# Value, bias and one-hot products on other row tiles and banks, and a new order, in an audio-tower kernel

## What was changed

- `value`: before, a chunk takes 24 products on two row tiles of 64, each with its own sequence's tokens against a weight of 64 rows and 66 columns; now `w_value` is stored as two blocks on a diagonal (128 rows, 132 columns), and one product serves both sequences of a pair, 12 a chunk. `val` has its axes in another order.
- `bias`: one fp32 product of 64 rows and 512 columns becomes two, on row tiles of 32, with 256 columns each, into two banks.
- `alike`: the four row tiles of 32 wrote pair by pair into the same two banks, tile p waiting for tile p-1. Now even tiles write to one bank and odd ones to the other; tiles 0 and 1 wait for nothing, 2 waits for 0 and 3 for 1.
- GpSimd's `norm` jobs are split into `norm` (the power) and `xn` (the product), which the plan can place apart; both stay on GpSimd.
- The two sort groups scatter into an `xs_sorted` buffer each, and both are zeroed at the start (24 stores of 256 KB where there were 12), so group 1's scatter no longer waits for group 0's strip loads. The sizes of the groups stay 8 and 8.
- All due times, some durations and the shared offsets of the plan are new, so every engine's order is new.

```diff
-GROUPS = 2
-BLOCKS = 384
+GROUP_SIZES = (8, 8)
+BLOCKS_OF = [-(-((n * SEQS * LEN - PATTERNS) // ROWS + PATTERNS) // (4 * STRIP)) * 4 * STRIP for n in GROUP_SIZES]
...
-    ("POOL norm1", 3.06, 0, 41.4, "DVE squared1", "PE turn1 1"),
+    ("POOL norm1", 1.81, 0, -328.3, "DVE squared1", "POOL xn1 1"),
+    ("POOL xn1", 1.16, 0, -124.8, "POOL norm1", "PE turn1 1"),
...
-FRONT_EACH, BACK_FROM, BACK_EACH = 136.77, 1084.7, 189.29
+FRONT_EACH, BACK_FROM, BACK_EACH = 38.44, 513.9, 93.59
...
-        xs_dram = dram("xs_sorted", (ROWS * BLOCKS, CH), BF16)
+        xs_dram = [dram(f"xs_sorted{i}", (ROWS * BLOCKS, CH), BF16) for i in (0, 1)]
...
-                for k in range(STRIPS):
-                    sp.dma_start(xs_dram.rearrange("(p n) c -> p (n c)", p=P)[:, k * STRIP * P:(k + 1) * STRIP * P], strip_xt[0][:, :])\
-                        .then_inc(xs_zeroed, 16)
+                for i in (0, 1):
+                    for k in range(BLOCKS // (4 * STRIP)):
+                        sp.dma_start(xs_dram[i].rearrange("(p n) c -> p (n c)", p=P)[:, k * STRIP * P:(k + 1) * STRIP * P], strip_xt[0][:, :])\
+                            .then_inc(xs_zeroed[i], 16)
...
                     for p in range(PAIRS):
                         r = slice(32 * p, 32 * p + 2 * DIGIT)
-                        if p:
-                            pe.wait_ge(alike_pair, (PAIRS - 1) * c + p)
+                        if p >= 2:
+                            pe.wait_ge(alike_pair, 2 * c + p - 1)
                         for h in (0, 1):
-                            mm = pe.matmul(ps("alike", c)[0:LEN, h, cols(p)], onehots_t[r, c, h, :], onehots_t[r, c, h, :],
-                                           start=False, stop=(p == PAIRS - 1))
-                        if p < PAIRS - 1:
+                            mm = pe.matmul(ps("alike", c)[0:LEN, p % 2, cols(2 * h + p // 2)], onehots_t[r, c, h, :], onehots_t[r, c, h, :],
+                                           start=False, stop=(p >= 2 and h == 1))
+                        if p < 2:
                             mm.then_inc(alike_pair, 1)
...
-                    for p in range(PAIRS):
-                        for part, w in (("hi", hi), ("hi", lo), ("lo", hi)):
-                            for h in (0, 1):
-                                mm = pe.matmul(at[:, h, p, :], norm[3][part][rows(h), cols(p)], w("w_value")[rows(h), :],
-                                               start=False, stop=(p == PAIRS - 1 and part == "lo"))
+                        for q in (0, 1):
+                            for part, w in (("hi", hi), ("hi", lo), ("lo", hi)):
+                                mm = pe.matmul(ps("value", c)[0:LEN, b, q * 2 * SUMMED_EVEN:(q + 1) * 2 * SUMMED_EVEN],
+                                               norm[3][part][:, cols(2 * b + q)], w("w_value"), start=False, stop=(q == 1 and part == "lo"))
...
-                    pe.matmul(ps("bias", c)[0:LEN, 0, :], gate_t[0:SEQS * EXPERTS, :], par("b_down")[0:SEQS * EXPERTS, :],
-                              start=True, stop=True).then_inc(fills("bias", c), 1)
+                    n = PAIRS * EXPERTS
+                    for b in (0, 1):
+                        mm = pe.matmul(ps("bias", c)[0:LEN, b, 0:PAIRS * CH], gate_t[b * n:(b + 1) * n, :],
+                                       par("b_down")[b * n:(b + 1) * n, b * PAIRS * CH:(b + 1) * PAIRS * CH], start=True, stop=True)
+                    mm.then_inc(fills("bias", c), 1)
...
+                elif name in ("xn1", "xn2", "xn3", "xn4"):
+                    scaled(pool, int(name[2]), c)
```

More of the change, by code:

```diff
@@ L35 @@
 GATE_AT = 1e-7
-GROUPS = 2
-GROUP_CHUNKS = CHUNKS // GROUPS
-GROUP_SEQS = BATCH // GROUPS
+GROUP_SIZES = (8, 8)
+GROUPS = len(GROUP_SIZES)
+GROUP_AT = [sum(GROUP_SIZES[:g]) for g in range(GROUPS + 1)]
+GROUP_OF = [g for g, n in enumerate(GROUP_SIZES) for _ in range(n)]
 PATTERNS = 1 << EXPERTS
 ROWS = 64
-BLOCKS = 384
-assert (GROUP_SEQS * LEN - PATTERNS) // ROWS + PATTERNS <= BLOCKS
+STRIP = 8
+BLOCKS_OF = [-(-((n * SEQS * LEN - PATTERNS) // ROWS + PATTERNS) // (4 * STRIP)) * 4 * STRIP for n in GROUP_SIZES]
+STRIPS_OF = [n // (4 * STRIP) for n in BLOCKS_OF]
+STRIP_AT = [sum(STRIPS_OF[:g]) for g in range(GROUPS + 1)]
+STRIP_OF = [(g, j) for g, n in enumerate(STRIPS_OF) for j in range(n)]
+BLOCKS = max(BLOCKS_OF)
 HALF_BLOCKS = BLOCKS // 2
-JS = BLOCKS // 4
-STRIP = 8
-STRIPS = JS // STRIP
 TABLE_OUTS = 4
@@ L53 @@
 DIGIT = 16
-RUNS = GROUP_SEQS // PAIRS
-SLOT_JOBS = GROUP_CHUNKS
+RUNS = 2 * max(GROUP_SIZES)
 FRONT = (
[L63 to L71, removed]
[9 rows of a table removed]
[L81 to L84, removed]
[11 rows of a table removed]
[L96 to L104, removed]
@@ new lines @@
+    ("SP load_x", 0.1, 3.0, -577.9, "", "ACT frames_hi 2, POOL frames_lo 2"),
+    ("ACT frames_hi", 1.04, 0, 676.6, "SP load_x", "PE conv 2"),
+    ("POOL frames_lo", 2.41, 0, 669.0, "ACT frames_hi", ""),
+    ("PE conv", 6.76, 0, 223.4, "POOL frames_lo", ""),
+    ("ACT odd", 1.04, 0, 749.9, "PE conv", "DVE conv 1"),
+    ("DVE conv", 1.35, 0, -538.5, "ACT odd", "PE turn 1"),
+    ("PE turn", 0.7, 0, -8.1, "DVE conv", ""),
+    ("ACT turn", 0.58, 0, -18.6, "PE turn", "DVE y 2"),
+    ("DVE norm1", 1.59, 0, 694.5, "ACT turn", "POOL xn1 1"),
[10 rows of a table added]
@@ new lines @@
+    ("ACT delta", 2.15, 0, 1797.7, "PE delta", "DVE scan 1"),
+    ("PE b", 1.04, 0, -635.7, "DVE turn1", ""),
+    ("DVE b", 1.2, 0, 215.2, "PE b, ACT x", ""),
+    ("DVE scan", 3.51, 0, 315.1, "DVE b, ACT delta", "PE y 1"),
[12 rows of a table added]
+    ("ACT signs", 0.64, 0, 734.3, "POOL xn2", ""),
+    ("PE gates", 1.32, 0, -531.0, "DVE turn2", ""),
+    ("DVE gates", 1.51, 0, -154.8, "PE gates", ""),
+    ("PE code", 0.73, 0, 61.2, "DVE gates", ""),
+    ("ACT code", 0.55, 0, 889.6, "PE code", ""),
+    ("PE alike", 1.79, 0, -300.5, "ACT code", ""),
@@ L105 @@
+    ("ACT alike", 0.97, 0, 755.2, "PE alike", "PE rank 1"),
+    ("PE rank", 0.8, 0, -888.5, "ACT alike", ""),
+    ("ACT rank", 0.2, 0, 692.6, "PE rank", ""),
 )
 BACK = (
[L107 to L110, removed]
[8 rows of a table removed]
-    ("ACT enc", 1.04, 0, 748.4, "PE enc", "PE phase 1"),
-    ("PE phase", 1.33, 0, -1034.1, "ACT enc", ""),
@@ L121 @@
[L121 to L129, removed]
@@ L158 @@
[L158 to L161, removed]
+    ("SP load_h2", 0.1, 2.5, -185.8, "", "DVE h3 2"),
+    ("POOL gather0", 5.26, 2.0, 73.1, "", "POOL ysum 2"),
+    ("POOL gather1", 5.26, 2.0, -558.7, "POOL gather0", ""),
+    ("POOL ysum", 1.21, 0, -324.4, "POOL gather0, POOL gather1", "DVE h3 1"),
[9 rows of a table added]
@@ new lines @@
+    ("ACT enc", 1.04, 0, 695.8, "PE enc", "PE phase 1"),
+    ("PE phase", 1.33, 0, -685.9, "ACT enc", ""),
+    ("ACT phase", 1.2, 0, 367.2, "PE phase", "ACT sin 1"),
+    ("PE value", 1.42, 0, 206.6, "DVE turn3", ""),
+    ("ACT value", 0.6, 0, 455.1, "PE value", "PE attend 1"),
+    ("DVE fold", 1.28, 0, 198.5, "ACT phase", ""),
+    ("ACT sin", 2.45, 0, -465.2, "DVE fold", "PE score 1"),
+    ("PE score", 1.29, 0, 199.3, "ACT sin", ""),
+    ("DVE score", 1.14, 0, 105.3, "PE score", "PE attend 1"),
@@ new lines @@
+    ("PE attend", 2.32, 0, 108.8, "DVE score, ACT value", ""),
+    ("DVE attend", 1.99, 0, -227.5, "PE attend", "DVE bias 2, POOL xn4 1"),
+    ("ACT squares4", 0.64, 0, 378.8, "DVE attend", "DVE squared4 1"),
[13 rows of a table added]
+    ("ACT logits_t", 0.66, 0, -190.0, "PE logits_t", "PE logits 1"),
+    ("PE logits", 1.27, 0, -931.0, "ACT logits_t", ""),
+    ("DVE logits", 1.94, 0, -1449.5, "PE logits", "DVE down3 1"),
+    ("ACT zth", 0.27, 0, -153.6, "DVE logits", ""),
+    ("DVE prob", 2.09, 0, 709.5, "ACT zth", "PE turn_gate 1"),
[8 rows of a table added]
@@ L162 @@
+    ("PE turn_gate", 0.33, 0, 413.6, "DVE prob", ""),
+    ("ACT turn_gate", 0.27, 0, 577.6, "PE turn_gate", "PE bias 1"),
+    ("PE bias", 0.8, 0, -775.7, "ACT turn_gate", ""),
+    ("DVE bias", 0.69, 0, 518.2, "PE bias", "POOL h5 1"),
+    ("POOL h5", 1.31, 0, 169.2, "DVE bias, DVE down3", "SP store_out 2"),
+    ("SP store_out", 0.1, 3.0, 749.4, "POOL h5", ""),
 )
 SORT = (
-    ("DVE sums", 0.69, 0, 832.6, "", ""),
-    ("PE totals", 0.48, 0, -1713.2, "DVE sums", ""),
-    ("DVE totals", 1.29, 0, 41.0, "PE totals", ""),
@@ L167 @@
[L167 to L172, removed]
+    ("DVE sums", 0.72, 0, 802.5, "", ""),
+    ("PE totals", 0.73, 0, -522.3, "DVE sums", ""),
+    ("DVE totals", 1.12, 0, -1005.0, "PE totals", ""),
+    ("PE cross", 0.52, 0, -1064.6, "DVE totals", ""),
@@ L173 @@
+    ("DVE cross", 4.19, 0, -20.8, "PE cross", ""),
+    ("PE columns", 1.17, 0, -141.1, "DVE cross", ""),
+    ("DVE columns", 1.06, 0, -936.0, "PE columns", ""),
+    ("PE block_gates", 0.92, 0, -340.4, "DVE columns", ""),
+    ("ACT block_gates", 0.5, 0, 1011.9, "PE block_gates", ""),
 )
 TABLE_STEP = (
-    ("PE table", 0.67, 0, 822.4, "", ""),
-    ("ACT table", 0.8, 0, -500.2, "PE table", ""),
+    ("PE table", 0.65, 0, -97.6, "", ""),
```

(114 more changed lines are left out.)

116 lines of the change are left out of this document (50 added, 66 removed), and 97 rows, old and new, of tables (BACK, FRONT).

## What the kernel has to compute

```python
h = _L0_tok_ref(x, ...)                                # convolution, relu
h = h + _L0_attn_ref(_layernorm(h), ...)               # selective scan
h = h + _L0_ffn_ref(_layernorm(h), ...)                # 8 gates pick and sum experts of signs: 256 patterns
h = h + _L1_attn_ref(_layernorm(h), ...)               # below
h = h + _L1_ffn_ref(_layernorm(h), ...)                # below

def _L1_attn_ref(x, ...):
    ...
    value = jnp.einsum('bld,ed->ble', x, vw) + vb
    ...
    return retrieved / norm

def _L1_ffn_ref(x, ...):
    H = jax.nn.gelu(xf @ W1 + b1, approximate=False)
    probs = jax.nn.softmax((H @ Wg + bg) / TEMP, axis=-1)
    assign = jnp.argmax(probs, axis=-1)
    for e in range(Wd.shape[0]):
        y = H @ Wd[e] + bd[e]
        sel = (assign == e)[:, None]
        out = out + jnp.where(sel, probs[:, e:e + 1] * y, 0.0)
```

## The kernel as it stood

| what | value |
|---|---|
| median of 3 runs (lowest to highest) | 965.69 us (964.54 to 966.54) |
| profiled execution, its time | 962.65 us |
| profiled execution, its span | 960.8 us |
| PE busy | 807.1 us (84%) |
| VectorE (DVE) busy | 619.6 us (64%) |
| GpSimd (POOL) busy | 530.4 us (55%) |
| ScalarE (ACT) busy | 470.8 us (49%) |
| PE busy in 700 to 800 us | 95.94 of 100 us |
| PE busy in 400 to 450 us | 28.14 of 50 us |

### Profiler output for the unedited kernel

How to read it: one execution, slowest core, us unless ns; L and a number is a source line. 1 busy time by engine, 2 the same in 40 slices (tenths; PEclk the granted TensorE clock), 3 DMA queues, 4 the chain that set the end, 5 groups by cost and what they waited for, 6 DMA issues and landing times. The chain is left out here.

```text
span 960.8 us, 16047 instructions
## 1 busy us (share of the span) xinstructions
PE 807.1 (84%) x5868; PEld 610.3 (64%) x5868; DVE 619.6 (64%) x1223; ACT 470.8 (49%) x646; POOL 530.4 (55%) x449
## 2 busy tenths in 40 slices
PE   4878999995889898565957788889999999999985
PEld 3755777784667677445645566656767766666653
DVE  4767787887455324446343535698867888887754
ACT  2444566642335667133733466845554565554520
POOL 5614345447888802778788886865556555322120
PEclk9967899975675677555686969898888899998988
DMA  5251112110000145101000453111001001000000
GB/s 208 83 183 32 42 33 64 32 33 18 20 20 20 45 108 141 49 10 31 11 20 11 104 135 91 26 26 26 18 14 26 24 24 25 11 12 11 11 10 11
DMA packets 27565, 43.67 MB, mean 45 GB/s; under 512 B 7640, under 2 KB 11608, under 8 KB 27336
## 3 DMA queue, kind: packets, MB, share of 16 engines
q1 hardware_dynamic: 19296, 38.77, 13.5%
q0 software_dynamic: 8192, 3.88, 2.5%
HBM read 23.38 MB, written 19.22 MB: 44 GB/s over the span
## 5 line engine op out<-in xcount | busy, mean ns | idle before, releaser
L1503 POOL DMA_INDIRECT yg<-y_sorted,place x128 | 136.1, 1063 | 45.3 <-issue 35.5
L1494 POOL DMA_INDIRECT xs_sorted<-xs,place x128 | 134.7, 1052 | 44.7 <-issue 37.4
L887 PE MATMUL slot<-w_hi,frames_or_hid_hi 128*117 128x512 f32 x256 | 105.6, 413 | 1.2 <-DVE picked L1280 1.2
L1276 DVE COPY_PREDICATED slot<-expert_bit,slot 117x512 f32<-117x512 int32 (+2 forms) x192 | 90.4, 471 | 23.6 <-PE slot L887 19.1
L887 PE MATMUL slot<-w_lo,frames_or_hid_hi 128*117 128x512 f32 x256 | 103.0, 402 | 0.0
L887 PE MATMUL slot<-w_hi,frames_or_hid_lo 128*117 128x512 f32 x256 | 102.5, 401 | 0.0
L1463 POOL TENSOR_TENSOR rstd_b<-ss_b,power 117x8 f32<-117x8 f32 x32 | 54.4, 1700 | 83.9 <-DVE ss_b L1111 80.6
L1463 POOL TENSOR_TENSOR rstd_a<-ss_a,power 117x8 f32<-117x8 f32 x32 | 53.0, 1655 | 76.5 <-DVE ss_a L1111 76.3
L1518 POOL TENSOR_TENSOR h<-h_bias,picked 117x512 f32<-117x512 f32 x16 | 22.4, 1402 | 123.1 <-DVE h_bias L1388 123.1
L694 PE MATMUL slot<-frames_or_hid_hi,taps_hi 128*128 128x472 f32 x128 | 53.3, 417 | 15.5 <-POOL frames_or_hid_lo L1478 13.5
L1052 ACT ACTIVATE frames_or_hid<-slot,kept 128x936 f32<-128x936 f32 x32 | 33.0, 1031 | 67.3 <-PE slot L682 67.3
(11 more groups left out here) (213 smaller groups left out, 2133.1 us busy)
## 6 DMA issues: line engine op xcount, KB each, us to landing
frames_or_hid<-x_dram SPq DMA_DIRECT2D x16, 500.0 KB, 3.6
staged<-xs_sorted SPq DMA_DIRECT2D x48, 128.0 KB
y_sorted<-staged SPq DMA_DIRECT2D x48, 128.0 KB
h_kept<-h SPq DMA_DIRECT2D x16, 234.0 KB
h<-h_kept SPq DMA_DIRECT2D x16, 234.0 KB
out_dram<-h SPq DMA_DIRECT2D x16, 234.0 KB
xs_sorted<-strip_xt SPq DMA_DIRECT2D x12, 256.0 KB, 4.2
xs_sorted<-xs,place POOLq DMA_INDIRECT x128, 2.2
```

The lines of the kernel that those rows point to most:

```text
L887: mm = pe.matmul(ps(name, c)[0:LEN, i, :], tokens[:, k, s % 2, cols(s // 2)], w("w_down")[:, down], start=(n == 0), stop=(n == 5))
L1276: dve.copy_predicated(pairs[:, :, :, 0, :], mask, pairs[:, :, :, 1 << k, :]).then_inc(select_dve, 1)
L1494: pool.indirect_dma_start(xs_dram, bass.IndirectOffsetOnAxis(place[0:LEN, q:q + 1], 0), xs[g][0:LEN, k * SEQS + 2 * p + h, :], None).then_ ...
L1503: pool.indirect_dma_start(yg[c % 2][0:LEN, 2 * p + half_, :], None, y_dram[g], bass.IndirectOffsetOnAxis(place[0:LEN, q:q + 1], 0)).then_i ...
```

## Timing with the edit

Faster: a run takes 2.8% less time than it did.

The changed kernel took 937.48 us (median of 4 executions, 936.56 to 943.48) against 966.12 us for the kernel before beside it: a ratio of 0.9717 with a 95% interval of 0.9674 to 0.9759. Run again later, beside the second set of experiments and on their chip, it took 935.79 us (6 executions, 929.34 to 942.67), ratio 0.9741 (0.9684 to 0.9797). So it is faster by 25 to 29 us, or 2.6 to 2.8%. Ratios here leave out executions that ran long at a lower granted clock, so a ratio and a quotient of medians can differ.

The account below looks back on a forecast made before the run. TensorE was taken to bound the kernel over most of its length; about 26 us of its work saved, some four fifths in full stretches, would take off about 20 us, with the order 5 us either way: 948 us, range 926 to 968.

Parts of the forecast that it names:

- TensorE bounds the full stretches and the middle is bound by other engines: TensorE busy 97.36 and 95.94 of 100 us in front and back stretches, only 28.14 of 50 around the sort.
- Value products, 0.6 to 1.0 us a chunk: Value products with bias, put at 2.31 us a chunk: half the number, twice the columns, saves 0.6 to 1.0 us.
- Bias products, 0.4 to 0.5 us: Bias products, 1.10 us a chunk: half the columns on two row tiles side by side saves 0.4 to 0.5 us.
- one-hots, 0.3 to 0.5: One-hot products, 1.42 us a chunk in four waiting steps: two banks make it two steps, saving 0.3 to 0.5 us.
- the 26 of the prediction: TensorE work saved over 16 chunks: 0.8, 0.45 and 0.4 us a chunk times 16, about 26 us.
- About 20 us come off if the order stays as good: Some four fifths of about 26 us saved on TensorE falls in full stretches, so about 20 us come off.
- The order, 5 us either way: Split normalisation and second scatter buffer give the plan more freedom around TensorE's waits, worth perhaps 5 us either way.
- the cheaper products don't shorten the waits for the second normalisation: TensorE's waits from 200 to 600 us, 19.9 us for this normalisation, come from other engines' small jobs and stay.
- The feared way to a slower kernel: Fronts placed ahead of backs leave less TensorE work around the sort; 30 us more idle there gives about 975 us.

## Review

### Why the prediction was right, and where its steps missed

The prediction was 948 us with a range of 926 to 968 and a chance of 0.78 of a gain; the median was 937.5. The direction was right. That the time came so near was partly luck, as the size was made up otherwise than the sum had it and a clock that moves the time by 20 us and more was not in it.

The main cause of the measured gain is that the back of the program, twelve chunks from about 640 us on, runs in 280.8 us where it took 315.4. In the profiled executions the gain lies in ten chunks, from the fourth to the fourteenth, 272.3 us before and 237.2 after (the last two take 43.1 and 43.5), and it has three parts. With the order alone new, TensorE is idle for 0.51 us in a chunk at full clock where it was idle for 1.99, about 15 us in ten. The cheaper products make a chunk shorter by 0.85 us, from 24.61 to 23.76, about 8 us. The rest, about 12 us, is the granted clock: it fell to half six times in these ten chunks and now falls in none of them. From 700 to 900 us its mean rose from 0.94 to 0.99, with TensorE busy for 191 us before and 195 after. About 8 us are given back by arriving there later.

*TensorE bounds the full stretches and the middle is bound by other engines.* That held. From 400 to 500 us TensorE is busy for 64 us in place of 70, and all of the gain lies in the full stretch at the end.

*Value products, 0.6 to 1.0 us a chunk.* This term was mis-sized. It was set against 2.31 us, taken as the products with their bias; that row holds the products alone, at a granted clock of 0.60 and then 0.50. At full clock the old form takes 1.35 us, or 1.71 with its bias products, and the new one 1.43 with them: 0.28 us saved. Twelve products of 132 columns on all rows start every 0.10 us, and twelve pairs of 66-column products on two row tiles also start every 0.10 us, so two row tiles already gave what the joint product gives; the small rest is in the bias products, which take up 0.36 us of the old form and 0.11 of the new.

*Bias products, 0.4 to 0.5 us; one-hots, 0.3 to 0.5.* Bias gave about 0.4 (1.10 us to 0.69; from start to the next product's start, 1.01 to 0.62). The one-hots gave more than was said, 1.42 to 0.72 us: with two banks the four dependent steps became two in time as well as in number. The Trainium skill, "TensorEngine Tiling (Array Packing)", section "Gotcha 1: PSUM Pressure", says that different row tiles can't write to one PSUM bank at the same time and go to different ones. The trace fits it, 1.42 us with all four in the same two banks, one after the other, and 0.72 with neighbours in different ones; no run here lets two row tiles write to one bank at once. The three together are 0.28 + 0.40 + 0.70 = 1.4 us a chunk, 22 us in 16 chunks, against the 26 of the prediction.

*About 20 us come off if the order stays as good.* What the products are worth depends on the order. With the new products in the old order the kernel took 963.4 us against 966.2, ratio 1.001 (0.9973 to 1.0047), so there the step is wrong: 16.7 us of TensorE's busy time went, and it was 5.8 us ahead at the fourth chunk of the back, but then the granted clock fell in every chunk in place of six of ten and TensorE's idle time grew by 5.5 us. In the new order the three products are worth about 2%, as much as was said: 958.4 us without them and 936 to 937 with them.

*The order, 5 us either way.* With the order alone new, the kernel took 958.4 us, ratio 0.9938 (0.9881 to 0.9994), about 6 us. That small sum is of two large terms: in the profiled executions it arrives 21.8 us later at the fourth chunk of the back and runs the next twelve 28.4 us faster. That the cheaper products don't shorten the waits for the second normalisation held: in the old order these went from 19.9 to 24.9 us with the new products, between 200 and 600 us. The split of the normalisation and the second scatter buffer are part of the new order, and no run takes them apart from it.

*The feared way to a slower kernel: TensorE idle for 30 us more around the sort.* It did not happen. Up to the fourth chunk of the back TensorE was idle for 125.2 us before, 127.9 with the order alone new, and 136.5 in the changed kernel. With the order alone new the delay came another way: TensorE was busy for 19.0 us more with about as many products, at a granted clock of 0.52 in place of 0.64 from 400 to 500 us.

*What was missing altogether is the granted clock.* The prediction took each row at its face and had no term for it. With the value products alone put back, 0.28 us a chunk more, the kernel took 964.6 us: all of the gain gone. With value and bias both put back, more work still, it took 945.05 us. In the profile of the first the clock fell in eight of ten chunks, at 3.07 us a fall; in that of the second it fell once and stayed full from 700 to 900 us. The falls came behind a stretch of mostly small products, with TensorE idle for no more than 0.53 us at a time. The Trainium skill, "TensorE: Matmul & The Clock Gate", section "HAM oscillation — how this bites in real kernels", puts such falls down to idle gaps of TensorE; this trace has falls to half clock with TensorE busy for 196.4 of 200 us, and here the measurement decides. The same page, section "A second HAM failure mode: psum-queue depth-cycling", tells of a clock that swings when the engine idles for very short times between groups of products. That is nearer to what is seen, though the falls begin behind a 0.53 us gap which the undisturbed kernels have too.

*What stays open.* Which content or timing tips the clock isn't settled. It isn't the amount of work: the changed kernel (23.76 us a chunk) and the one with value and bias back (24.62) keep it, the one with the value products back (24.20) loses it, and with the bias products alone put back (24.16) the same program took 938 us in one execution and 962 in another. It isn't the small products by themselves either, as the changed kernel has them too. Falls, once begun, mostly come again at the same job of the next chunks, 27.3 us apart in two different kernels; why is not shown. The three parts of the gain above are counted in one profiled execution of each kernel, and the kernel before alone ranged from 953 us at a mean granted clock of 0.831 to 973 at 0.805, so the clock's part can be larger or smaller in others.

### What to carry to other kernels

Read the granted clock beside each duration before using it: a row taken at half clock overstates what a change saves. Where TensorE bounds a loop and its clock falls in it, compare the loop's period with and without a fall; a few tenths of a microsecond of work may go with several microseconds of time, so test parts of a change together and in the final order, and don't add up gains measured one at a time: the same three products were worth 3 us in one order of the jobs and 21 in another. Row tiles of small products that wait for each other's bank are worth separate banks; joining two row tiles into one wider product is not worth much where the pair already starts as fast.

### What the runs showed of the hardware

The granted clock can fall to half though TensorE is busy for 98% of the time: 0.88 in the mean from 700 to 900 us with 196.4 us busy. Such falls cost 3.07 us each where TensorE was idle for 0.5 us of a chunk, and 1.95 us where it had been idle for 2 us and part of the fall was taken out of that.

With the old value products in both, taking 0.4 us of bias work a chunk off TensorE made the kernel 19.5 us slower (945.05 to 964.58 us); in the profiled executions the clock fell once with that work and eight times without it.

A pair of 66-column products on two row tiles of 64 starts every 0.10 us at full clock, as does one of 132 columns on 128 rows.
